# One-hots of a list's fold: ScalarE makes every second one alone, SyncE issues the stores of the columns, VectorE works two groups ahead

**Profile.** The page is one execution under the profiler, slowest core; times in us unless marked ns, Lnnn a source line. Parts: engine busy times, 40 slices in busy tenths (PEclk is TensorE's granted clock), DMA queues, the critical chain, the costliest instruction groups (busy, mean ns, idle before and its releaser), DMA issues.

```text
span 8982.5 us, 280463 instructions
## 1 busy us (share of the span) xinstructions
PE 7086.5 (79%) x71517; PEld 5869.0 (65%) x71518; DVE 5794.7 (65%) x20464; ACT 3743.7 (42%) x11486; POOL 6053.4 (67%) x8200
## 2 busy tenths in 40 slices
PE   2788888888557777777778886888888888588887
PEld 2555555555446666666667886777767777577777
DVE  5777777777675555555555666578755688655887
ACT  5555555555342222222224556510045200356996
POOL 2777777777347777777774445777757777677773
PEclk5555555555565555555658898999999999799999
DMA  3455555543412222222225556965659755697555
GB/s 109 141 152 154 152 152 154 152 125 92 44 43 65 66 66 66 66 65 66 66 63 155 158 153 220 307 180 156 145 160 306 216 156 155 132 307 247 155 155 96
DMA packets 862015, 1261.27 MB, mean 140 GB/s; under 512 B 223555, under 2 KB 685597, under 8 KB 861823
## 3 DMA queue, kind: packets, MB, share of 16 engines
q1 hardware_dynamic: 553968, 697.48, 25.3%
q0 software_dynamic: 229664, 550.49, 24.4%
q10 hardware_dynamic: 78320, 12.56, 0.8%
HBM read 762.51 MB, written 497.41 MB: 140 GB/s over the span
## 4 chain that ended last, share of the span: by engine, by line
issue 29%; POOL 15%; PE 15%; DVE 13%; DMA 13%; SPq 7%; DVEq 6%; ACT 1%; POOLq 1%; ACTq 0%
PE banks L973 12%; POOL rows_dram L702 10%; DMA G<-table,idx_st 6%; SPq L551 5%; POOL G L617 4%; DMA units_dram<-MD 3%; DVE AGG L1801 2%; DVE S L1791 2%; DVE X L1801 2%; DVE AGG L1466 2%; DMA BIG<-units_dram,idx_u 2%; DVEq L1450 1%; DVEq L1801 1%; DVEq L1804 1%; SPq L546 1%
## 5 line engine op out<-in xcount | busy, mean ns | idle before, releaser
L702 POOL DMA_INDIRECT rows_dram<-H,idx_st x1664 | 1620.6, 974 | 516.3 <-issue 500.1
L617 POOL DMA_INDIRECT G<-table,idx_st x1664 | 1585.1, 953 | 544.9 <-issue 394.1
L626 POOL DMA_INDIRECT BIG<-units_dram,idx_u x1488 | 1490.7, 1002 | 477.1 <-issue 300.1
L973 PE MATMUL banks<-BIG,S 64*128 64x96 f32 x14880 | 1101.6, 292 | 236.1 <-DVE S L1791 198.2
L973 PEld LDWEIGHTS banks<-BIG,S 64*128 64x128 f32 x14880 | 962.7, 199 | 368.7 <-issue 330.9
L973 PE MATMUL banks<-BIG,CT 64*128 64x96 f32 x14880 | 1078.8, 287 | 107.0 <-DVE CT L1791 64.5
L973 PEld LDWEIGHTS banks<-BIG,CT 64*128 64x128 f32 x14880 | 944.5, 195 | 234.7 <-issue 192.4
L789 PE MATMUL banks<-WE,CT 32*128 32x192 f32 x3328 | 788.0, 595 | 382.8 <-DVE Z L1489 360.3
L1801 DVE TENSOR_TENSOR AGG<-AGG,banks 128x96 f32 x2976 | 749.8, 252 | 327.4 <-PE banks L973 70.3
L1279 ACT ACTIVATE MD<-banks 128x384 f32<-128x384 f32 x1488 | 727.1, 490 | 559.7 <-DMA units_dram<-MD 414.7
L789 PEld LDWEIGHTS banks<-WE,CT 32*128 32x128 f32 x3328 | 420.1, 306 | 697.6 <-DVE Z L1489 662.1
(11 more groups left out here) (310 smaller groups left out, 12423.6 us busy)
## 6 DMA issues: line engine op xcount, KB each, us to landing
units_dram<-MD SPq DMA_DIRECT2D x1488, 192.0 KB, 4.0
rows_dram<-blank SPq DMA_DIRECT2D x166, 600.0 KB
BIG<-rows_dram SPq DMA_DIRECT2D x248, 400.0 KB, 3.6
Z<-src_dram SPq DMA_DIRECT2D x279, 256.0 KB, 4.3
BIG<-dst_dram SPq DMA_DIRECT2D x416, 128.0 KB, 3.1
CT<-in_eaT SPq DMA_DIRECT2D x1664, 16.0 KB
G<-table,idx_st POOLq DMA_INDIRECT x1664
rows_dram<-H,idx_st POOLq DMA_INDIRECT x1664, 2.3
```

Of the source, the lines that this page charges most:

```text
L617: return pool.indirect_dma_start(out=G[:, u, 0:width], out_offset=None, in_=src_table, in_offset=bass.IndirectOffsetOnAxis(ap=idx_st[:, u: ...
L626: pool.indirect_dma_start(out=RD[:, r % DR_SLOTS, :], out_offset=None, in_=units_dram, in_offset=bass.IndirectOffsetOnAxis(ap=idx_u[:, par ...
L702: pool.indirect_dma_start(out=rows_dram, out_offset=bass.IndirectOffsetOnAxis(ap=idx_st[:, u:u + 1], axis=0), in_=MSG[:, u, :], in_offset= ...
L973: last = mm(banks_[h][:, 0:F], hot[own, u, :], rows[own, u * rows.shape[1] // UNIT:u * rows.shape[1] // UNIT + F], start=(u == 0), stop=(u ...
```

**Old kernel.**

- time, median of 3 runs: 9020.38 us (9011.71 to 9029.04)
- profiled execution: 8984.25 us, span 8982.5 us
- first product of the list's fold: at 4738.4 us of the span
- busy in 4900 to 5100 us, all in the fold: PE 177.91, DVE 127.51, ACT 104.99, POOL 81.94 us of 200
- granted TensorE clock in that stretch: 0.90 of full speed
- from 4750 to 5250 us: 6034 products, 16 for each group, or 5.30 us for four groups
- GpSimd's subtraction there (L715): 189 of them, mean 1.09 us
- ScalarE's square and relu on 512 elements (L1244, L1246): 0.61 to 0.63 us each
- ScalarE's issue of the two stores (L1256, L1257): 0.41 and 0.39 to 0.46 us

**Task.**

```python
msg = x[src] * edge_weight[:, None]
agg = jax.ops.segment_sum(msg, dst, num_segments=12500)
x = layernorm(x + agg)            # layer 1; layers 0, 2 and 3 have matrices around the sum
```

**Patch.** GpSimd's loop over the odd groups is gone. ScalarE makes the square of (place - column) itself, with four instructions of 128 elements, each with one place as its bias, and then the relu as before. The two stores of each four groups are issued by SyncE, behind the load that goes to the same place of the ring; the first round's loads stand ahead of the loop and the last round's stores behind it. VectorE makes its one-hot two groups ahead in the list's fold, and three ahead in the later folds as before. With that the one-hot of group r + 2 comes before the adds of an even group r, and before the reading of block numbers where r is a multiple of four.

```diff
@@ -528,17 +528,31 @@
 
             for u in range(RING):
                 sp.wait_ge(s_sc[u], 16 * PAIRS)
-            with sp.Fori(0, SROUNDS) as i:
+            def store_columns(i, q):
+                sp.dma_start(src_dram[ds(i * (FR * GROUP_ROWS) + q * (4 * GROUP_ROWS), 4 * GROUP_ROWS)].rearrange("(c e) -> c e", e=P), SRT[:, q, :]).then_inc(s_src, 16)
+                sp.dma_start(units_dram[ds(i * (FR * UNITS) + q * (4 * UNITS), 4 * UNITS), UNIT * F:UW].rearrange("(r p) k -> p r k", p=P), MT[:, q, :, :]).then_inc(s_meta, 16)
+
+            def load_rows(i, r):
+                sp.dma_start(RB[:, r:r + 2, :, :].rearrange("p r u f -> p r (u f)"),
+                             rows_dram[ds(i * (FR * GROUP_ROWS) + r * GROUP_ROWS, 2 * GROUP_ROWS), :].rearrange("(r p u) f -> p r (u f)", r=2, p=P)).then_inc(s_rb[r // 2], 16)
+
+            for r in range(0, FR, 2):
+                load_rows(0, r)
+            with sp.Fori(1, SROUNDS) as i:
                 for r in range(0, FR, 2):
                     sp.wait_ge(fold_sum, i * FR + r + 2)
+                    sp.nop(nofuse=True)
                     if r % 4 == 0:
-                        sp.nop(nofuse=True)
                         sp.wait_ge(src_t, i * 4 + (r // 4 + 1))
                         sp.nop(nofuse=True)
                         sp.wait_ge(src_ev, i * 4 + (r // 4 + 1))
-                    sp.nop(nofuse=True)
-                    sp.dma_start(RB[:, r:r + 2, :, :].rearrange("p r u f -> p r (u f)"),
-                                 rows_dram[ds(i * (FR * GROUP_ROWS) + r * GROUP_ROWS, 2 * GROUP_ROWS), :].rearrange("(r p u) f -> p r (u f)", r=2, p=P)).then_inc(s_rb[r // 2], 16)
+                        sp.nop(nofuse=True)
+                    load_rows(i, r)
+                    if r % 4 == 0:
+                        store_columns(i - 1, r // 4)
+            for q in range(4):
+                sp.wait_ge(src_ev, SROUNDS * 4 + q + 1)
+                store_columns(SROUNDS - 1, q)
 
             def load_src(p, b, k):
                 sp.wait_ge(e_hot, b * 4 + (listed(p) + 4))
@@ -707,13 +721,6 @@
             pool.memset(NOROW[:, UNIT * F:UW].rearrange("p (u k) -> p u k", k=2)[:, :, 0:1], NOBODY).then_inc(steps_ready, 1)
             pool.wait_ge(steps_ready, 6)
             pool.dma_start(units_dram[NO_UNIT:NO_UNIT + P, :], NOROW).then_inc(s_norow, 16)
-            pool.wait_ge(du_mm, PAIRS + 1)
-            with pool.Fori(0, SROUNDS) as i:
-                for r in range(1, FR, 2):
-                    pool.wait_ge(s_rb[r // 2], i * 16 + 16)
-                    pool.wait_ge(fold_sum, i * FR + (r + FR - 7))
-                    pool.tensor_tensor(HOT_ODD[r // 2 % 4], iota_row[:, :].unsqueeze(1).to_broadcast([P, UNIT, P]),
-                                       RB[:, r, :, F:F + 1].to_broadcast([P, UNIT, P]), ALU.subtract).then_inc(pool_step, 1)
             pool.wait_ge(s_norow, 16)
             pool.wait_ge(s_meta, 16 * (SGROUPS // 4 + 1))
             skewed(pool, GROUPS, [(self_loops, 0)])
@@ -1240,8 +1247,11 @@
             def odd_hot(i, r):
 
                 hot = HOT_ODD[r // 2 % 4]
-                act.wait_ge(pool_step, i * (FR // 2) + (r // 2 + 5))
-                act_fn(hot, hot, ACT.Square).then_inc(act_step, 1)
+                act.wait_ge(s_rb[r // 2], i * 16 + 16)
+                act.wait_ge(fold_sum, i * FR + (r + FR - 7))
+                for u in range(UNIT):
+                    last = act_fn(hot[:, u, :], iota_row[:, :], ACT.Square, bias=RB[:, r, u, F:F + 1], scale=-1.0)
+                last.then_inc(act_step, 1)
                 act.wait_ge(act_step, i * FR + (r + 1))
                 act_fn(hot, hot, ACT.Relu, bias=1.0, scale=-1.0).then_inc(act_step, 1)
 
@@ -1252,9 +1262,6 @@
                     act.wait_ge(s_meta, i * 64 + 16)
                 act_fn(SRT[:, q, :], PS[6 + q % 2][0:4 * UNIT, 0:P], ACT.Copy)
                 act_fn(MT[:, q, :, :].rearrange("p r (u k) -> p r u k", k=2), RB[:, 4 * q:4 * q + 4, :, F + 1:F + 3], ACT.Copy).then_inc(src_ev, 1)
-                act.wait_ge(src_ev, i * 4 + (q + 5))
-                act.dma_start(src_dram[ds(i * (FR * GROUP_ROWS) + q * (4 * GROUP_ROWS), 4 * GROUP_ROWS)].rearrange("(c e) -> c e", e=P), SRT[:, q, :]).then_inc(s_src, 16)
-                act.dma_start(units_dram[ds(i * (FR * UNITS) + q * (4 * UNITS), 4 * UNITS), UNIT * F:UW].rearrange("(r p) k -> p r k", p=P), MT[:, q, :, :]).then_inc(s_meta, 16)
 
             for r in (1, 3):
                 odd_hot(0, r)
@@ -1809,6 +1816,7 @@
             def fold(n, local):
 
                 rounds = DROUNDS if n else SROUNDS
+                ahead = AHEAD if n else 2
 
                 def adds(i, r, b):
                     if r % 4 == 0:
@@ -1820,17 +1828,17 @@
                     if n or r % 2 == 0:
                         group_hot(n, i, r, local)
 
-                for r in range(AHEAD):
+                for r in range(ahead):
                     hots(0, r)
                 with dve.Fori(0, rounds - 1) as i:
                     b = None
                     for r in range(FR):
-                        hots(i + (r + AHEAD) // FR, (r + AHEAD) % FR)
+                        hots(i + (r + ahead) // FR, (r + ahead) % FR)
                         b = adds(i, r, b)
                 b = None
                 for r in range(FR):
-                    if r + AHEAD < FR:
-                        hots(rounds - 1, r + AHEAD)
+                    if r + ahead < FR:
+                        hots(rounds - 1, r + ahead)
                     b = adds(rounds - 1, r, b)
                 dve.wait_ge(fold_added, added(n + 1) + ADDED_FIRST)
```

**Predicted.** VectorE was taken to bound the list's fold at full clock: 4.88 - 0.32 - 0.45 = 4.1 us per four groups. 0.75 us x 0.8 x 124 = 74 us, less a quarter, gave 55 us: 8965 us, 8 in 10 between 8925 and 9005.

**Outcome.** The kernel now needs 1.2% less time.

The kernel takes 8910.76 us (median of 4 runs, 8905.62 to 8914.65) against 9017.66 us before (4 runs): a ratio of 0.9879, 95% interval 0.9864 to 0.9895, or 107 us less. The profiled execution took 8914.65 us.

The account below looks back on a forecast made before the run.

Parts of the forecast that it names:

- VectorE sets the pace at full clock: In the list's fold, VectorE, not TensorE, sets the pace at full clock; four groups go from 4.88 to 4.1 us.
- The reading of block numbers is hidden: In the list's fold, a one-hot ahead of the reading hides about 0.45 us of VectorE's 0.80 us idle time.
- GpSimd's leaving removes the slow one-hots: In the list's fold, one one-hot of two takes 1.00 us, not 0.68, beside GpSimd's subtraction; without GpSimd 0.32 us goes.
- the half clock stays for a fifth of the groups, or grows: In the list's fold, about a fifth of fours run at half clock and gain nothing; slower case: half, 9057 us.
- another quarter: Taken off the fold's 74 us gain for more throttling and ScalarE's own delays, leaving 55 us.
- the 74 that the forecast had there: Gain in the list's fold before the quarter: 0.75 us x 0.8 x 124 fours = 74 us.
- ScalarE stays near 4 us in four groups and off the path: In four groups of the fold, ScalarE gains 1.0 us of odd one-hots and loses 1.2 us of store issue.
- SyncE's loads have slack: In the list's fold, SyncE's loads have over ten groups of slack.

**Why the prediction was right in direction and 54 us short.**

The measured time is 8910.76 us, below the forecast of 8965 us and below its range of 8925 to 9005.

**The main cause of the gain is the place of VectorE's one-hots in its own order of work.** It hides part of each reading of block numbers, moves the one-hots off GpSimd's subtraction, and frees the PSUM banks that TensorE waits for sooner, and TensorE's clock no longer falls. With VectorE two groups ahead in place of three and nothing else changed, the kernel had 0.9884 of the time before, and the whole change has 0.9879 (0.9864 to 0.9895); the fold took 548.9 us in both, against 651.5 before. Handing the odd one-hots to ScalarE and the stores to SyncE added nothing measurable to that.

**That VectorE sets the pace at full clock: right.** Four groups (between two readings of block numbers) took 4.88 us and take 4.28. The forecast was 4.1; the gain of four groups was given as 0.75 us and measured 0.60. The reading of block numbers is hidden less well than was taken: with GpSimd gone and VectorE three ahead four groups take 4.54 us, so the new order by itself saves 0.26 us, not 0.45, though the idle time at the reading falls from 0.77 to 0.28 us.

**That GpSimd's leaving removes the slow one-hots: a wrong attribution.** The 0.34 us are real (four groups went from 4.88 to 4.54 us when ScalarE and SyncE took over as in the change and VectorE stayed three ahead; that kernel had 0.996 of the time, 36 us less). But VectorE two groups ahead removes them with GpSimd still at work, as its subtraction then falls on the adds: with that edit alone 3 of 248 one-hots took over 0.8 us. The Trainium skill, page "SBUF — State Buffer", section "Who interferes with whom", says that a VectorE instruction with two SBUF inputs contends with a GpSimd instruction that reads SBUF, and that one with at most one SBUF input does not, outside the modes that use both ports. By that rule a one-hot meets it and an add with a PSUM operand doesn't; the trace agrees, with 1.00 against 0.68 us for the one and 1.44 us for four adds with GpSimd beside them or without.

**That the half clock stays for a fifth of the groups, or grows: the step that failed most.** The fold has 124 fours, stretches of four groups. The prediction let a gain of 0.75 us count in four fifths of them only, as a fifth ran at half clock and would stay so, and took off another quarter for more half clock and for ScalarE. The two steps took 38 us off 93. In the runs the granted clock went from 0.89 to 1.00 over 400 us of the fold, and no part of the fold after the change ran at half clock. What it hung on was not looked at: TensorE's wait at the end of each round of 16 groups, 1.51 us in the kernel before, for the PSUM banks of the group two back (group 13), behind a reading of block numbers and a one-hot. In the kernel before, the clock fell after 25 of the 31 such waits, and nowhere else in the fold. Four orders of VectorE's work show it, all with GpSimd's subtraction in place; without the subtraction the first gives the same wait and clock (and a fold of 619.9 us), and the last the same in all three numbers:

| place of the next round's first one-hot | other one-hots | TensorE's wait | clock, 4800 to 5200 us | fold |
|---|---|---|---|---|
| ahead of group 13's adds | three ahead (before) | 1.51 us | 0.89 | 651.5 us |
| behind group 13's adds | three ahead | 1.10 us | 0.94 | 626.8 us |
| ahead of group 13's adds | two ahead | 1.23 us | 0.92 | 595.8 us |
| behind group 13's adds | two ahead | 0.51 us | 1.00 | 548.9 us |

Putting that single one-hot back, with all others two ahead, costs 46.9 us of the fold: 0.72 x 31 = 22 us by the wait itself, and about 25 us by the clock that falls after it. So of 102.6 us, 55.7 came with the seven other one-hots and 46.9 with this one, whose place ahead of group 13's adds the prediction did not price.

The starts of the transposes, one after each four groups, give an estimate of the same for the whole change. Where the clock stayed full, the four fours of a round took 3.96, 5.04, 4.89 and 6.09 us before, 19.98 us together; the mean round took 21.18. So the half clock cost about 1.2 us in each round, 37 us in 31. After the change a round takes 17.88 us, 2.1 less than the 19.98, or 65 us in 31 rounds. The 102.6 us are therefore some 65 at full clock, against the 74 that the forecast had there before its quarter came off, and some 37 of half clock that was no longer granted, where the forecast had a loss.

The Trainium skill, page "TensorE: Matmul & The Clock Gate", section "A second HAM failure mode: psum-queue depth-cycling", describes, for another kernel in bf16, short idle times between groups of products, from going round the PSUM banks, which let the clock swing between its two levels. By that rule the bank wait lowers the clock; the trace agrees, with 32 products at 3.73 us (1.2 GHz) after a wait of 1.51 or 1.23 us, and at 2.03 us (2.4 GHz) after one of 0.51.

**That ScalarE stays near 4 us in four groups and off the path: right, and it hangs on the stores.** An odd one-hot costs it 0.63 us more (1.26 in place of 0.63; the forecast said 0.5), and its busy time is 4.0 us in four groups. After the change it copies a column every 4.28 us in step with VectorE, and TensorE doesn't wait for it. With the stores given back to ScalarE and all else as in the change, ScalarE needs 5.30 us, TensorE waits for it, and the kernel has 0.9997 (0.9986 to 1.0009) of the time before. So moving the stores pays for moving the subtraction, and the two together bring nothing beyond the new order.

**That SyncE's loads have slack: right as far as it was looked at.** Over 4850 to 5250 us after the change no engine waits for a load of rows, though the stores stand in the same queue.

What stays open: why the clock falls in some rounds and not in others with the same wait. That the wait makes the clock fall is argued from when and how often it fell; no run changed the wait and nothing else, as each order also moves VectorE's other work. Moving the stores or the subtraction alone was not measured either.

**What to carry to other kernels.**

When banks are used in a ring that doesn't divide the loop, look for the one group that reuses a pair early, and put nothing ahead of the adds that free it: one comparison of 0.68 us in each of 31 rounds cost 46.9 us here. Where TensorE runs at half clock, look at what it waited for just ahead of the fall before taking the clock as given. Before work is moved to another engine to escape contention, try a shift of the order by one step, which here did all of it with one number of VectorE's loop; and when a change has several parts, run the cheapest alone.

**What the runs showed of the hardware that was not expected.**

- A wait of TensorE of 1.1 to 1.5 us was enough to be followed by half clock for several us: after 25 of 31 waits of 1.51 us in the kernel before, 15 of 30 of 1.23, and 10 of 31 of 1.10; none followed waits of 0.51 us.
- An instruction of VectorE that reads two operands in SBUF took 1.00 us in place of 0.68 with GpSimd's subtraction beside it; adds with an operand in PSUM were not changed by it. Where the one-hot started first, at 5026.01 in the kernel before, it kept its 0.69 us, and the subtraction from 5026.04 took 1.56 us in place of 1.05.
- A reading of eight block numbers into registers costs VectorE 0.78 to 0.80 us of idle time behind adds and 0.28 us behind a one-hot of 0.68 us.
- Four instructions of ScalarE on 128 elements take 1.26 us where one on 512 takes 0.61 to 0.63.
